# First attention: the mask added to the scores by TensorE in two parts, maxima subtracted by VectorE, the tick table one tick shorter

## The chip, the cores and the metric

The kernel runs on all eight cores of one Trainium2 chip. Each core works on 16 of the 128 sequences, and no core waits for another. The metric is the device time of the slowest core in microseconds (us). Engines are named as in the profile: PE is TensorE (PEld its weight loads), DVE VectorE, ACT ScalarE, POOL GpSimd, SP SyncE.

## What is computed

A decoder of two layers over `x` of 128 sequences x 64 rows x 128 features. Each layer is attention, a second mixing block over a context and a mixture of eight experts, each added to its input after a layer norm. The change touches the first layer's attention only:

```python
scores = jnp.einsum('bhqd,bhkd->bhqk', Q, K) / scale          # 16 heads of 8 features
mask = _tpms_mask(L, phase, threshold, temperature)           # one 64 x 64 mask per head
scores = scores + TPMS_WEIGHT * jnp.log(mask + 1e-06)[None]   # TPMS_WEIGHT = 0.3
attn = jax.nn.softmax(scores, axis=-1)
out = jnp.einsum('bhqk,bhkd->bhqd', attn, V)
out = out.transpose(0, 2, 1, 3).reshape(B, L, H)
return out @ Wo + bo
```

After it come a decayed running sum over the context, multiplied in ("cross" in the kernel), and the experts.

## The kernel before

A core's 1,024 rows are eight tiles of 128 rows (two sequences each), in two halves of four tiles. The scores of a tile are 128 x 1,024 (16 heads x 64 keys) and fill two PSUM banks, `s_ps`, of which there is one set; `scored` and `e` in SBUF have two buffers each.

Each engine has a list of its own, written out by hand. `at_ticks(engine, (start, n, fn), ...)` emits, for tick 0, 1, 2, ..., each stage whose window holds the tick, in the order in which the stages stand in the call: in a tick, stage `fn` handles tile `tick - start`. Engines run their lists in order and wait on semaphores, so the table is an order and no clock. `late(t, fn)` starts at tick t for tiles 0 to 4 and puts tiles 5 to 7 one tick later.

A tile's way: `scores` (PE, tick 0), `add_bias` (DVE, 0: adds the scaled mask out of PSUM into `scored`, then takes the maxima `top` of it), `shift` (POOL, 0: subtracts the maxima in place), `exponentials` (ACT, 1), `turn_weights` (PE transposes, 2), `evacuate_weights` (ACT, 2), `weigh_values` (PE, 3), `normalise` (DVE, 4), `turn_outputs` and `project_outputs` (PE, 4) around `evacuate_outputs` (ACT, 4), `residual` (DVE, 4), then the cross: `cross_invert` (POOL, 4), `normalise_cross` (ACT, 5), `cross` (DVE, 6), `expert_invert` (POOL, 6), `normalise_front` (ACT, 6), `turn_front` (PE, 7), `front` (ACT, 7). Tile i is i ticks later in each. `hidden_products`, the experts' first products, start at tick `BODY` = 11, after `gate_logits`; the first of them needs `front` of tiles 0 to 3 and the output of all eight tiles. Beside this, upper expert weights are parted (`part_up`, ACT and DVE), the second half's keys spread (`spread_keys`), the context scanned (`run_context`, DVE) and turned (`turn_context`, PE), and constants of the second layer combined (`combine`, POOL, ticks 2 to 5).

`stay_busy` is products of a constant tile, `kept.idle`, whose results nothing reads. They stand in `busy_before_turn` (ticks 3 to 9, three or four products ahead of the weight transposes) and `busy_after_scores` (ticks 8 to 10, four). A line of `stay_busy` is L519, as in `pe.matmul(bank[:, into, :], kept.idle[:, :], ...)`; the operands are of the type float32r.

Lines in the profile: L512 scores, L752 and L754 add and maxima, L400 POOL's subtraction, L960 exponential, L536 weight transposes, L965 their evacuation, L547 `weigh_values`, L568 and L574 output transposes and projection, L583 front transpose, L983 and L984 front copies, L988 ScalarE's copy of an upper weights' part, L184 normalisations, L779 residual, L774 VectorE's part of the upper weights, L770 scan, L495 value projection, L919 evacuation of turned rows, L43 to L45 the experts' first products.

Of the kernel before, what the change touches and what calls it, by code (L numbers as in the profile page):

```python
# [6 lines left out]
F32 = mybir.dt.float32  # L7
# [182 lines left out]
def first_layer(nc, io, kept, early):  # L190
# [4 lines left out]
    with phase(nc, "one") as (sb, ps, sem, sems, open_block):  # L195
# [46 lines left out]

        up = sb("up", [P, UP_RING, 4, P])
# [32 lines left out]
        warm_set, warmed, bound_ready, factors_ready, mask_done, bias_ready, xn_dve = sems(  # L276
            "warm_set", "warmed", "bound_ready", "factors_ready", "mask_done", "bias_ready", "xn_dve")
# [4 lines left out]
        s_done, added_bias, topped, shifted_ready, e_ready, pt_done, pt_ready, o_done, inverted, out_ready = sems(  # L282
            "s_done", "added_bias", "topped", "shifted_ready", "e_ready", "pt_done", "pt_ready", "o_done", "inverted", "out_ready")
# [14 lines left out]
        apart_pool, apart_dve, idle_set = sems("apart_pool", "apart_dve", "idle_set")  # L298
# [7 lines left out]
        BODY, LATER, ADD_LATER = 11, 3, 4  # L306
# [67 lines left out]
        def _(pool):  # L374
# [4 lines left out]
            pool.memset(kept.idle[:, :].bitcast(F32), 1.0).then_inc(idle_set, 1)  # L379
# [7 lines left out]
            norm_invert_first(pool)  # L387
            norm_invert(pool, 1)
# [57 lines left out]
            def combine(k):  # L446
# [3 lines left out]
                for n, step_of in enumerate(COMBINED[k]):  # L450
                    if at + n:
# [4 lines left out]
            at_ticks(pool, (7 + JT - 1, 1, lambda _: part_rows(JT - 1)), (6, NT, lambda i: expert_invert(pool, i)),  # L456
                     (2, 1, lambda _: spread_keys(1)), (0, NT, shift),
                     (4, NT, lambda i: cross_invert(pool, i)), *late(7, lambda i: i == JT - 1 or part_rows(i)),
                     *each((3, 6), bias_rows), (BODY + ADD_LATER, 2 * EX - LAST, add), (NEXT, 2, lambda k: next_invert(pool, k)),
# [4 lines left out]
        def _(pe):  # L464
# [34 lines left out]
            def scores(i):  # L499
# [7 lines left out]
                wait(pe, added_bias, i)  # L507
                for b in range(2):
                    at = slice(i * TILE + b * S, i * TILE + (b + 1) * S)
                    for hf in range(2):  # L510
                        rows = slice(hf * S, (hf + 1) * S)
                        last = pe.matmul(s_ps[b * S:(b + 1) * S, hf * ST:(hf + 1) * ST], q_all[rows, at],  # L512
                                         kblock[rows, :, at], start=True, stop=True, tile_position=(hf * S, b * S))
                last.then_inc(s_done, 1)

            def stay_busy(into, count):

                for _ in range(count):
                    pe.matmul(bank[:, into, :], kept.idle[:, :], kept.idle[:, None, :].broadcast_to([P, 4, P]), start=True, stop=True)  # L519

            def busy_before_turn(i):
                pe.wait_ge(pt_ready, i)
                stay_busy(PT_BANK, 3 if i < 5 else 4)

            def busy_after_scores(_):
                pe.wait_ge(added_bias, NT)
# [75 lines left out]
            def hidden_products(m):  # L602
# [5 lines left out]
                if m == 0:  # L608

                    pe.wait_ge(added_bias, NT)  # L610
# [46 lines left out]
            def ask(k):  # L657
# [18 lines left out]
            pe.wait_ge(idle_set, 1)  # L676
# [19 lines left out]
        def _(dve):  # L696
# [36 lines left out]
            def scale_mask():  # L733
                dve.wait_ge(sines, 3)
                dve.tensor_scalar(bias[:, :], bias[:, :], 0.3, None, ALU.mult).then_inc(bias_ready, 1)
# [135 lines left out]
            def queries_next(n):  # L871
# [19 lines left out]
            scale_mask()  # L891
            at_ticks(dve, (4, NT, normalise), *each(LOGITS[:1], route_scores), (BODY, 2 * EX, products), (6, NT, cross), (0, NT, add_bias),
                     (BODY - 3, 3, lambda k: [part_up(UP_RING * k // 3 + n) for n in range(UP_RING // 3)]), (4, NT, residual),
# [8 lines left out]
        def _(act):  # L902
# [50 lines left out]
            def mask_logarithms():  # L953
                act.wait_ge(sines, 2)
                act.activation(bias[:, :], bias[:, :], ACT.Ln, bias=least[:, 0:1]).then_inc(sines, 1)

# [1178 lines left out]
```

## Time and profile before

| | us |
|---|---|
| runs: 388.98, 390.89, 389.9 | median 389.9 |
| profiled execution, whole time | 392.02 |
| its span, slowest core (core 0) | 390.2 |
| spans of the eight cores | 383.3 to 390.2 |
| granted TensorE clock, mean of each core | 0.964 to 0.991 |
| busy on core 0: PE / DVE / ACT / POOL | 344.2 / 273.0 / 219.5 / 166.6 |

The profile is one execution on one core at a time; the views below are of the core that their group names. A row of the timeline gives start, duration, engine, line and operation, written and read tiles, and in brackets how long the engine was idle before and for whom. A granted clock of 1.00 is 2.4 GHz and of 0.50 is 1.2 GHz. Busy times of matmuls overlap: they are pipelined.

### The profile page before, as it was taken

The page shows a single profiled execution, that of the slowest core. Times are in us where ns is not written, and L with a number is a line of the kernel's source. Part 1 is how long each engine was busy: PE and PEld are TensorE (multiplying, and loading weights), DVE is VectorE, ACT ScalarE, POOL GpSimd, SP SyncE. Part 2 cuts the span into 40 slices and gives each one's busy share as a digit, 9 for nine tenths or more (in the row PEclk, how much of TensorE's full clock was granted, in tenths as well). Part 3 has the DMA queues.
Part 4 walks back from the last instruction along what each step waited for, and adds up shares of the span by engine and source line. Part 5 has one row for each costly group of instructions (what it writes and reads, how often), then busy time and mean ns, then how long its engine had stood idle before and what let it go on. Part 6 is the DMA issues. An engine that isn't in the chain of part 4 may idle for free. (4 is left out here: it accounts for less than half of the span.)

```text
span 390.2 us, 9426 instructions; the slowest of 8 cores (383.3 to 390.2 us)
## 1 busy us (share of the span) xinstructions
PE 344.2 (88%) x3627; PEld 270.2 (69%) x3627; DVE 273.0 (70%) x598; ACT 219.5 (56%) x415; POOL 166.6 (43%) x236
## 2 busy tenths in 40 slices
PE   2787979987998999958889988799999999999994
PEld 0344657775886788635677876776777788988884
DVE  4687895659979987548998348959853368565554
ACT  3967655347887679744566854426666454222220
POOL 4439798332633445427955434728932220000000
PEclk9996995899999999998999999899999999999999
DMA  7600000410000000039000003000302010000000
GB/s 183 227 2 1 3 2 2 141 37 3 0 3 0 1 2 1 3 100 279 7 2 3 2 2 111 3 0 4 109 2 55 0 55 1 3 0 29 0 2 28
DMA packets 4670, 13.70 MB, mean 35 GB/s; under 512 B 1289, under 2 KB 1426, under 8 KB 4370
## 3 DMA queue, kind: packets, MB, share of 16 engines
q1 hardware_dynamic: 4626, 13.10, 11.0%
q8 instruction: 29, 0.48, 0.5%
q14 instruction: 15, 0.12, 0.1%
HBM read 12.57 MB, written 0.52 MB: 34 GB/s over the span
## 5 line engine op out<-in xcount | busy, mean ns | idle before, releaser
L1970 ACT ACTIVATE kept_qT<-two_bank 128x512 f32<-128x512 f32 x32 | 19.0, 597 | 45.5 <-PE two_bank L45 45.4
L1803 DVE TENSOR_TENSOR kept_qT<-two_bank,kept_qT 128x512 f32<-128x512 f32 x32 | 21.8, 690 | 21.9 <-PE two_bank L45 19.8
L429 POOL TENSOR_TENSOR kept_x<-one_key_memory,kept_x 128x512 f32<-128x512 f32 x18 | 25.3, 1406 | 26.6 <-ACT one_key_memory L1029 24.5
L43 PE MATMUL one_bank<-kept_xnT_high,one_up_high 128*128 128x512 f32 x72 | 29.7, 412 | 5.5 <-DVE one_key_memory L841 5.3
L841 DVE SCALAR_TENSOR_TENSOR one_key_memory<-one_bank,one_up_b,one_key_memory 128x512 f32<-128x512 f32 x36 | 26.0, 746 | 8.8 <-ACT one_key_memory L1007 8.4
L1628 PEld LDWEIGHTS two_bank<-two_key_memory,kept_qT 128*128 128x128 f32 x256 | 30.6, 192 | 1.4 <-issue 0.3
L1628 PE MATMUL two_bank<-two_key_memory,kept_qT 128*128 128x128 f32 x256 | 31.2, 275 | 0.2 <-DVE kept_x L1816 0.2
L1007 ACT ACTIVATE one_key_memory<-one_bank,one_up_b 128x512 f32<-128x512 f32 x36 | 24.4, 693 | 12.0 <-PE one_bank L45 9.1
L45 PE MATMUL one_bank<-kept_xnT_high,one_up_low 128*128 128x512 f32 x72 | 28.2, 392 | 0.0
L44 PE MATMUL one_bank<-kept_xnT_low,one_up_high 128*128 128x512 f32 x72 | 28.1, 391 | 0.0
L43 PE MATMUL two_bank<-kept_xnT_high,two_up_high 128*128 128x512 f32 x64 | 26.6, 415 | 0.0
L45 PE MATMUL two_bank<-kept_xnT_high,two_up_low 128*128 128x512 f32 x64 | 25.2, 393 | 0.0
L44 PE MATMUL two_bank<-kept_xnT_low,two_up_high 128*128 128x512 f32 x64 | 25.0, 391 | 0.0
L1029 ACT ACTIVATE one_key_memory<-one_bank,one_cw 128x128 f32<-128x128 f32 x64 | 18.2, 375 | 5.8 <-PE one_bank L639 5.6
L1306 POOL TENSOR_TENSOR two_scored<-two_scored,two_top 128x1024 f32<-128x1024 f32 x8 | 15.2, 1903 | 11.8 <-DVE two_top L1673 11.6
L43 PEld LDWEIGHTS one_bank<-kept_xnT_high,one_up_high 128*128 128x128 f32 x72 | 13.5, 188 | 9.2 <-issue 6.8
L639 PEld LDWEIGHTS one_bank<-one_down_memory,one_key_memory 128*128 128x128 f32 x144 | 18.0, 191 | 2.5 <-issue 0.8
L400 POOL TENSOR_TENSOR early_scored<-early_scored,one_top 128x1024 f32<-128x1024 f32 x8 | 15.3, 1916 | 10.2 <-DVE one_top L754 10.0
L1338 POOL TENSOR_TENSOR two_e<-two_e,two_inv 128x1024 f32<-128x1024 f32 x8 | 15.2, 1905 | 10.3 <-DVE two_inv L1743 10.3
L519 PE MATMUL one_bank<-kept_idle 128*128 128x512 f32 x56 | 19.4, 477 | 0.0
L1331 POOL TENSOR_TENSOR two_scored<-two_scored,two_top 128x1024 f32<-128x1024 f32 x8 | 15.2, 1905 | 9.4 <-DVE two_top L1736 9.2
L1816 DVE SCALAR_TENSOR_TENSOR kept_x<-two_bank,two_cw,kept_x 128x128 f32<-128x128 f32 x64 | 17.9, 342 | 1.9 <-PE two_bank L1628 1.6
(327 smaller groups left out, 939.8 us busy)
## 6 DMA issues: line engine op xcount, KB each, us to landing
one_up<-in_up SPq DMA_DIRECT2D x3, 768.0 KB, 8.7
two_ao_memory<-in_up SPq DMA_DIRECT2D x4, 512.0 KB, 4.8
two_wout<-in_xout SPq DMA_DIRECT2D x1, 1024.0 KB, 12.5
two_key_memory<-in_down SPq DMA_DIRECT2D x1, 1024.0 KB, 5.9
kept_latent_w<-in_latent_w SPq DMA_DIRECT2D x1, 576.0 KB, 8.3
one_down_memory<-in_down SPq DMA_DIRECT2D x1, 576.0 KB, 5.2
kept_x<-in_x SPq DMA_DIRECT2D x2, 256.0 KB, 5.8
one_r_memory<-in_ctxT SPq DMA_DIRECT2D x1, 512.0 KB, 8.5
```

Source lines behind the costliest of these rows:

```text
L43: pe.matmul(out, w_high, m_high, start=True, stop=False)
L44: pe.matmul(out, w_high, m_low, start=False, stop=False)
L45: return pe.matmul(out, w_low, m_high, start=False, stop=True)
L429: pool.tensor_tensor(rows, weighed[:, n % RING], rows, ALU.add).then_inc(added, 1)
L519: pe.matmul(bank[:, into, :], kept.idle[:, :], kept.idle[:, None, :].broadcast_to([P, 4, P]), start=True, stop=True)
L639: last = pe.matmul(bank[:, EXPERT_BANK + n % 2, at], hidden[:, m % R, at], down[:, y, :], start=True, stop=True)
L841: dve.scalar_tensor_tensor(out=prod[:, m % R, hf, :], in0=bank[:, H_BANK + 2 * hf + 1, :], scalar=up_b[:, ei, 2 * hf + 1:2 * hf + 2], in1= ...
L1007: act.activation(first[:, m % R, hf, :], bank[:, H_BANK + 2 * hf, :], ACT.Identity, bias=up_b[:, ei, 2 * hf:2 * hf + 1]).then_inc(first_re ...
L1029: last = act.activation(weighed[:, n % RING, j, :], product[:, j, :], ACT.Copy, scale=cw[:, s * JT + j, y:y + 1])
L1628: last = pe.matmul(bank[:, EXPERT_BANK + m % 2, at], hidden[:, m % RING, c, at], down[:, m % E, c, :], start=(c == 0), stop=(c == 1))
L1803: dve.tensor_tensor(hidden[:, m % RING, hf, :], bank[:, H_BANK + 2 * hf + 1, :], first[:, m % RING, hf, :], ALU.mult)\
L1970: act.activation(first[:, m % RING, hf, :], bank[:, H_BANK + 2 * hf, :], ACT.Silu).then_inc(first_ready, 1)
```

## The change

The scaled mask is parted into a high part of float32r (`mask_high`, ScalarE: copy with scale 0.3) and the rest (`mask_low`, VectorE). For each tile TensorE adds both to the scores in PSUM, as products with the identity `kept.same`, four products of 512 columns. VectorE takes the maxima from PSUM and subtracts them on the way out of PSUM; POOL's subtraction, VectorE's add and its scaling of the mask go. Scores of the next tile wait for the subtraction (`shifted_ready`) instead of the add. `busy_before_turn` goes, and `busy_after_scores` stands ahead of the transposes in ticks 8 and 9. All stages from `turn_weights` on move up by one tick, `BODY` to 10; `exponentials` stay at tick 1. In ScalarE's list `evacuate_weights` goes behind the front copies and the normalisations. TensorE's projections of both halves' values come in tick 0. `kept.idle` (ones) becomes `kept.same` (the identity), copied by POOL once the weights are there; the fillers use it.

```diff
-        BODY, LATER, ADD_LATER = 11, 3, 4
+        BODY, LATER, ADD_LATER = 10, 3, 4
...
-            pool.memset(kept.idle[:, :].bitcast(F32), 1.0).then_inc(idle_set, 1)
...
             norm_invert_first(pool)
+            pool.wait_ge(project_in, 16)
+            pool.tensor_copy(kept.same[:, :], ident).then_inc(same_set, 1)
             norm_invert(pool, 1)
...
-            def shift(i):
-                pool.wait_ge(topped, i + 1)
-                apart(pool, apart_pool)
-                pool.tensor_tensor(by_head(scored[:, i % 2, :]), by_head(scored[:, i % 2, :]),
-                                   top[:, i % 2, :, None].broadcast_to([P, H, S]), ALU.subtract).then_inc(shifted_ready, 1)
...
-                wait(pe, added_bias, i)
+                if i == 0:
+                    pe.wait_ge(same_set, 1)
+                wait(pe, shifted_ready, i)
...
-                                         kblock[rows, :, at], start=True, stop=True, tile_position=(hf * S, b * S))
+                                         kblock[rows, :, at], start=True, stop=False, tile_position=(hf * S, b * S))
+                if i == 0:
+                    pe.wait_ge(mask_parted_low, 1)
+                for hf in range(2):
+                    columns = slice(hf * ST, (hf + 1) * ST)
+                    pe.matmul(s_ps[:, columns], kept.same[:, :], mask_high[:, columns], start=False, stop=False)
+                    last = pe.matmul(s_ps[:, columns], kept.same[:, :], mask_low[:, columns], start=False, stop=True)
                 last.then_inc(s_done, 1)
...
-            def busy_before_turn(i):
-                pe.wait_ge(pt_ready, i)
-                stay_busy(PT_BANK, 3 if i < 5 else 4)
...
-            at_ticks(pe, (0, NT, scores), (0, 1, lambda _: project_keys(1)), (0, 2, project_values), (1, 1, lambda _: project_queries(1)),
-                     (0, 1, bias_row), *each(LOGITS[:1], gate_logits),
-                     (BODY, 2 * EX, hidden_products),
-                     (3, NT - 1, lambda k: busy_before_turn(k + 1)),
-                     (4, JT, turn_outputs), (2, NT, turn_weights), (4 + JT, JT, lambda k: turn_outputs(JT + k)),
-                     (4, NT, project_outputs), (3, NT, weigh_values), *late(7, turn_front), (2, 2, turn_context),
+            at_ticks(pe, (0, NT, scores), (0, 1, lambda _: project_keys(1)), (0, 1, lambda _: [project_values(s) for s in range(2)]),
+                     (1, 1, lambda _: project_queries(1)), (1, 1, bias_row), *each(LOGITS[:1], gate_logits),
+                     (BODY, 2 * EX, hidden_products), (NT, BODY - NT, busy_after_scores),
+                     (3, JT, turn_outputs), (1, NT, turn_weights), (3 + JT, JT, lambda k: turn_outputs(JT + k)),
+                     (3, NT, project_outputs), (2, NT, weigh_values), *late(6, turn_front), (2, 2, turn_context),
...
-            def add_bias(i):
+            def shift(i):
                 dve.wait_ge(s_done, i + 1)
-                if i == 0:
-                    dve.wait_ge(bias_ready, 1)
+                dve.tensor_reduce(top[:, i % 2, :], by_head(s_ps), axis=AX.X, op=ALU.max).then_inc(topped, 1)
+                dve.wait_ge(topped, i + 1)
                 wait(dve, e_ready, i - 1)
-                dve.tensor_tensor(scored[:, i % 2, :], s_ps, bias[:, :], ALU.add).then_inc(added_bias, 1)
-                dve.wait_ge(added_bias, i + 1)
-                dve.tensor_reduce(top[:, i % 2, :], by_head(scored[:, i % 2, :]), axis=AX.X, op=ALU.max).then_inc(topped, 1)
+                dve.tensor_tensor(by_head(scored[:, i % 2, :]), by_head(s_ps), top[:, i % 2, :, None].broadcast_to([P, H, S]), ALU.subtract)\
+                    .then_inc(shifted_ready, 1)
...
-                     (0, 1, lambda _: keys(1)), (0, 1, lambda _: values(0)), (1, NT - 1, exponentials), (1, 1, lambda _: queries(1)),
-                     (1, 1, lambda _: values(1)),
-                     (4, NT, evacuate_outputs), (2, NT, evacuate_weights), (NT, 1, lambda _: exponentials(NT - 1)),
-                     (2, 1, lambda _: spread_keys(1)), (0, 2, square_context), (2, 2, evacuate_context), *late(7, front),
-                     (3, UP_RING, part_up), (BODY + 1, EX - UP_RING, lambda k: part_up(UP_RING + k)), (5, NT, normalise_cross),
-                     *late(6, normalise_front), *each(LOGITS[1:], lambda _: route_exponentials(1), 1), *each(MIX, evacuate_mix),
+                     (0, 1, lambda _: keys(1)), (0, 2, values), (1, NT, exponentials), (1, 1, lambda _: queries(1)),
+                     (3, NT, evacuate_outputs),
+                     (2, 1, lambda _: spread_keys(1)), (0, 2, square_context), (2, 2, evacuate_context), *late(6, front),
+                     (3, UP_RING, part_up), (BODY + 1, EX - UP_RING, lambda k: part_up(UP_RING + k)), (4, NT, normalise_cross),
+                     *late(5, normalise_front), (1, NT, evacuate_weights), *each(LOGITS[1:], lambda _: route_exponentials(1), 1), *each(MIX, evacuate_mix),
...
+            def part_mask():
+                act.wait_ge(sines, 3)
+                act.activation(mask_high[:, :], bias[:, :], ACT.Copy, scale=0.3).then_inc(mask_parted_high, 1)
```

VectorE's `part_mask` (one `scalar_tensor_tensor`: mask times 0.3 less the high part) stands where `scale_mask` stood, ScalarE's ahead of the second `evacuate_rows`; VectorE's and POOL's lists move up by one tick in the same way, with no other change of order.

## Rows read from the trace of the kernel before

**Rows 1.** Spans of the cores: us from first to last instruction, mean granted clock.

```profile
core 0: 390.2 us, clock 0.964
...
core 3: 383.5 us, clock 0.988
```

**Rows 2.** Single lines, core 0, then core 3: duration ns min/median/max, first and last start.

```profile
L43 PE MATMUL one_bank<-kept_xnT_high,one_up_high x72: 387/389/500, 79.9 to 156.0; 128*128 128x512 f32 x72
...
L43 PE MATMUL one_bank<-kept_xnT_high,one_up_high x72: 387/389/632, 73.7 to 151.3; 128*128 128x512 f32 x72
...
L512 PE MATMUL one_bank<-one_key_memory,early_q_all x64: 589/600/640, 17.8 to 50.4; 64*64 64x512 f32 x64
```

**Rows 3.** Timeline of core 0, start of the attention: start, us, engine, line, tiles, [idle].

```profile
11.87 0.20 POOL L152 TENSOR_SCALAR one_ln_spread<-one_ln_moments 128x4 f32<-128x4 f32 x1 [2.90 <-DVE one_ln_moments L143]
...
17.25 0.60 ACT L919 ACTIVATE early_pt_memory<-one_bank 128x512 f32<-128x512 f32 x1
...
18.15 1.09 PE L512 MATMUL one_bank<-one_key_memory,early_q_all 64*64 64x512 f32 x8 [0.94 <-DVE one_key_memory L744]
...
20.23 1.15 PE L495 MATMUL one_bank<-one_project_w,early_pt_memory 128*64 128x64 f32 x32
...
23.45 1.50 DVE L770 TENSOR_TENSOR_SCAN one_r_memory<-one_decay,one_r_memory 128x512 f32<-128x512 f32 x1 [1.67 <-ACT one_r_memory L969]
...
27.59 2.88 DVE L770 TENSOR_TENSOR_SCAN one_r_memory<-one_decay,one_r_memory 128x512 f32<-128x512 f32 x1
...
31.64 1.98 PE L512 MATMUL one_bank<-one_key_memory,early_q_all 64*64 64x512 f32 x8 [2.98 <-DVE early_scored L752]
...
38.76 1.09 PE L512 MATMUL one_bank<-one_key_memory,early_q_all 64*64 64x512 f32 x8
```

**Rows 4.** Timeline of core 5, TensorE in one steady tick.

```profile
46.76 1.09 PE L512 MATMUL one_bank<-one_key_memory,early_q_all 64*64 64x512 f32 x8
...
47.78 0.96 PE L519 MATMUL one_bank<-kept_idle 128*128 128x512 f32 x3
...
51.38 1.09 PE L512 MATMUL one_bank<-one_key_memory,early_q_all 64*64 64x512 f32 x8
```

**Rows 5.** Stretches of core 0: busy us (count) per engine, granted clock, DMA share, GB/s.

```profile
56.00:58.00 2.00, 0.77 (x14) 0.65 (x15) 1.79 (x5) 2.00 (x3) 1.80 (x4) 1.00 0.00 0
...
66.00:68.00 2.00, 2.00 (x13) 1.67 (x11) 0.55 (x2) 1.23 (x4) 1.27 (x3) 0.50 0.00 0
```

**Rows 6.** Tile early_scored, core 0: duration ns min/median/max of each instruction.

```profile
L752 DVE TENSOR_TENSOR early_scored<-one_bank,early_bias x8: 1192/1225/1227, 19.3 to 56.6; 128x1024 f32<-128x1024 f32 x8
L754 DVE TENSOR_REDUCE one_top<-early_scored x8: 1220/1220/1220, 20.6 to 57.9; 128x16 f32<-128x1024 f32 x8
L400 POOL TENSOR_TENSOR early_scored<-early_scored,one_top x8: 1902/1904/1969, 22.0 to 59.7; 128x1024 f32<-128x1024 f32 x8
L960 ACT ACTIVATE early_e<-early_scored x8: 1052/1058/1060, 23.9 to 64.5; 128x1024 f32<-128x1024 f32 x8
```

**Rows 7.** Timeline of core 5, VectorE from a residual to the next weights' part.

```profile
63.28 0.28 DVE L779 TENSOR_TENSOR kept_x<-one_bank,kept_x 128x128 f32<-128x128 f32 x1
...
65.79 1.26 DVE L774 TENSOR_TENSOR one_up_low<-one_up,one_up_high 128x512 fp32r<-128x512 f32 x2
```

**Rows 8.** Timeline of core 5, from a front transpose through ScalarE's next steps.

```profile
58.18 0.33 PE L583 MATMUL one_bank<-one_project_w,one_r_memory 128*128 128x128 f32 x1
...
58.88 0.63 ACT L988 ACTIVATE one_up_high<-one_up 128x512 fp32r<-128x512 f32 x1
...
59.40 0.49 ACT L184 ACTIVATE one_r_memory<-kept_x,one_cln_shift,one_cln_rstd 128x128 f32<-128x128 f32 x1
...
59.79 0.48 ACT L184 ACTIVATE one_r_memory<-kept_x,one_eln_shift,one_eln_rstd 128x128 f32<-128x128 f32 x1
...
60.63 1.02 ACT L965 ACTIVATE early_pt_memory<-one_bank 128x1024 f32<-128x1024 f32 x1
...
61.54 1.06 ACT L960 ACTIVATE early_e<-early_scored 128x1024 f32<-128x1024 f32 x1
```

More of the change, by code:

```diff
@@ L241, in first_layer @@
         decay, rT = sb("decay", [P, ST]), sb("rT", [P, NT, D])
+        mask_high, mask_low = (sb(n, [P, HK], F32R) for n in ("mask_high", "mask_low"))
         up = sb("up", [P, UP_RING, 4, P])
@@ L275, in first_layer @@
         step, angles_done, sines, cleared = sems("step", "angles_done", "sines", "cleared")
-        warm_set, warmed, bound_ready, factors_ready, mask_done, bias_ready, xn_dve = sems(
-            "warm_set", "warmed", "bound_ready", "factors_ready", "mask_done", "bias_ready", "xn_dve")
+        warm_set, warmed, bound_ready, factors_ready, mask_done, mask_parted_high, mask_parted_low, xn_dve = sems(
+            "warm_set", "warmed", "bound_ready", "factors_ready", "mask_done", "mask_parted_high", "mask_parted_low", "xn_dve")
         xn_ready, t_done, xnT_ready, q_done, q_ready, k_done, k_ready, v_done, values_ready, spread_dve, spread_act, \
@@ L297, in first_layer @@
                 "next_rows", "next_keys_done", "next_keys", "ask_done", "ask_act", "ask_dve")
-        apart_pool, apart_dve, idle_set = sems("apart_pool", "apart_dve", "idle_set")
+        apart_pool, apart_dve, same_set = sems("apart_pool", "apart_dve", "same_set")
         block = open_block()
@@ L455, in _ @@
             spread_keys(0)
[L456 to L459, printed above, removed]
+            at_ticks(pool, (6 + JT - 1, 1, lambda _: part_rows(JT - 1)), (5, NT, lambda i: expert_invert(pool, i)),
+                     (2, 1, lambda _: spread_keys(1)),
+                     (3, NT, lambda i: cross_invert(pool, i)), *late(6, lambda i: i == JT - 1 or part_rows(i)),
+                     *each((2, 5), bias_rows), (BODY + ADD_LATER, 2 * EX - LAST, add), (NEXT, 2, lambda k: next_invert(pool, k)),
                      (COMBINE, len(COMBINED), combine))
@@ L518, in stay_busy @@
                 for _ in range(count):
-                    pe.matmul(bank[:, into, :], kept.idle[:, :], kept.idle[:, None, :].broadcast_to([P, 4, P]), start=True, stop=True)
-            def busy_before_turn(i):
-                pe.wait_ge(pt_ready, i)
-                stay_busy(PT_BANK, 3 if i < 5 else 4)
+                    pe.matmul(bank[:, into, :], kept.same[:, :], kept.same[:, None, :].broadcast_to([P, 4, P]), start=True, stop=True)
             def busy_after_scores(_):
-                pe.wait_ge(added_bias, NT)
+                pe.wait_ge(shifted_ready, NT)
                 stay_busy(S_BANK, 4)
@@ L608, in hidden_products @@
                 if m == 0:
-                    pe.wait_ge(added_bias, NT)
+                    pe.wait_ge(shifted_ready, NT)
                     pe.wait_ge(pt_ready, NT)
@@ L731, in temperature @@
                 dve.tensor_scalar(bound[:, :], thr, inv_t[:, 0:1], -1.0, ALU.mult, ALU.mult).then_inc(bound_ready, 1)
-            def scale_mask():
-                dve.wait_ge(sines, 3)
-                dve.tensor_scalar(bias[:, :], bias[:, :], 0.3, None, ALU.mult).then_inc(bias_ready, 1)
+            def part_mask():
+                dve.wait_ge(mask_parted_high, 1)
+                dve.scalar_tensor_tensor(out=mask_low[:, :], in0=bias[:, :], scalar=0.3, in1=mask_high[:, :].bitcast(F32),
+                                         op0=ALU.mult, op1=ALU.subtract).then_inc(mask_parted_low, 1)
             def keys(s):
@@ L890, in _ @@
             spread_keys(0)
-            scale_mask()
-            at_ticks(dve, (4, NT, normalise), *each(LOGITS[:1], route_scores), (BODY, 2 * EX, products), (6, NT, cross), (0, NT, add_bias),
-                     (BODY - 3, 3, lambda k: [part_up(UP_RING * k // 3 + n) for n in range(UP_RING // 3)]), (4, NT, residual),
+            part_mask()
+            at_ticks(dve, (3, NT, normalise), *each(LOGITS[:1], route_scores), (BODY, 2 * EX, products), (5, NT, cross), (0, NT, shift),
+                     (BODY - 3, 3, lambda k: [part_up(UP_RING * k // 3 + n) for n in range(UP_RING // 3)]), (3, NT, residual),
                      (2, 1, lambda _: spread_keys(1)), (1, 1, bias_row), (0, 2, run_context),
@@ L955, in mask_logarithms, with part_mask @@
                 act.activation(bias[:, :], bias[:, :], ACT.Ln, bias=least[:, 0:1]).then_inc(sines, 1)
+            def part_mask():
+                act.wait_ge(sines, 3)
+                act.activation(mask_high[:, :], bias[:, :], ACT.Copy, scale=0.3).then_inc(mask_parted_high, 1)
             def exponentials(i):
@@ L1064, in _ @@
             spread_keys(0)
+            part_mask()
             evacuate_rows(1)
@@ L1351, in stay_busy @@
                 for _ in range(count):
-                    pe.matmul(bank[:, into, :], kept.idle[:, :], kept.idle[:, None, :].broadcast_to([P, 4, P]), start=True, stop=True)
+                    pe.matmul(bank[:, into, :], kept.same[:, :], kept.same[:, None, :].broadcast_to([P, 4, P]), start=True, stop=True)
             def busy_before_turn(i):
@@ L2007, in build @@
         kept.latent_w, kept.mean, kept.sums = (keep(n, [P, w]) for n, w in (("latent_w", 2 * S + H * S), ("mean", S), ("sums", H * S // 2)))
-        kept.idle = keep("idle", [P, P], F32R)
+        kept.same = keep("same", [P, P], F32R)
         with ExitStack() as attention:
```

5 lines of the change are left out of this document (2 added, 3 removed).

## The prediction

> **What bounds the kernel now.** I read the spans of the cores first, then where each core's first expert product starts, then the timeline and the stretches of core 0 with their granted clock, last the single steps of the first attention. The chain of work that ended last reaches back only into the second layer, so it doesn't help here. Core 0 sets the time with 390.2 us, core 3 needs 383.5 [rows 1]. The first expert product starts at 79.9 on core 0 and at 73.7 on core 3 [rows 2], so what follows takes 310.3 and 309.8: the same. The change edits only what lies ahead of that product, so the forecast is the moment at which it starts. The 6.2 us between the two cores are TensorE's clock. Core 0 waits 2.98 ahead of tile 3's scores, which then take 1.98 instead of 1.09, and its next scores start 7.1 later [rows 3], where an undisturbed tick takes 4.6 [rows 4]: 2.5 lost. From 56 to 58 TensorE is idle for 1.23 of 2.00 us, and later the granted clock is 0.50, the level of 1.2 GHz, still so at 66 to 68 [rows 5]. Set to core 0's first scores (18.15 against 17.8 [rows 2, 3]), core 3's 73.7 would be 74.05; of core 0's 5.85 above that, 2.5 are the early stretch and 3.35 the late one.
>
> In a steady tick TensorE is the bound: from 46.76 to 51.38, 4.62, it goes from scores through fillers, transposes and products to the next scores nearly without a pause [rows 4]. The scores' own path per tile is add 1.225, maxima 1.220, POOL's subtraction 1.904, exponential 1.058 [rows 6], spread over three ticks: POOL's 1.9 lies on no tick's bound.
>
> **First tile.** The mask's scaling leaves VectorE. ScalarE makes the high part, 1.06 by the exponential's form [rows 6], in the place where it turned to the second rows' copy at 17.25 [rows 3]: ready at 18.3. VectorE's low part has two full-width sources; I take 1.2, as the add [rows 6]: ready at 19.6. Four mask products follow; three fillers of their form take 0.96 [rows 4], so four about 1.2 with their tail. Scores 0 are complete at 20.75, not at 19.24 (18.15 + 1.09): 1.5 late. Queued behind TensorE's new wait are the second half's keys and both value projections, 1.15 each [rows 3], one of which moves up a tick; behind ScalarE's 1.06 the row copy and the exponential's table load. The copy of the identity falls into 2.90 of POOL's idle time [rows 3] and costs nothing while the weights come before its end.
>
> **A steady tick.** TensorE loses the fillers (0.96) and gains the masks: 2.21 from the scores' start to their completion, 4.85 for the tick. VectorE reads the sums at once: maxima 1.22 and subtraction 1.22, both from PSUM, 2.48 with gaps. Scores i+1 wait for the subtraction now instead of the add, since the banks are single: 2.21 + 0.07 + 2.48 + 0.05 = 4.81 per tile, a ring that was 2.4 before (1.09 + 1.225 + gaps) and so hidden. From tick 5 on VectorE has 2.51 of residual, normalising and cross work [rows 7] beside 2.4 of the shift: 4.9. So a tick is 4.8 to 4.9 against 4.6.
>
> No row shows a reduction of 1,024 elements out of PSUM. From below: 1.220, as from SBUF; from above: 1.225, as the add that does read PSUM [rows 6]. I take 1.22; over eight tiles the ends are 0.04 apart. The rows of add and maxima differ by 0.005 whatever their source. The Trainium skill (VectorE: DVE Perf Modes, section on the TRN2 errata) gives a VectorE pass a fixed 120 cycles with a PSUM source and 58 with an SBUF one; by that, an estimate from the page, each maximum would be 0.065 dearer and the time some 0.45 longer. The trace speaks against it.
>
> **Early ticks, by hand.** Scores start at 18.15; 23.8 (the 1.5 and one more value projection); 29.05 (VectorE's first scan, 1.50 [rows 3], stands between the first two shifts); 33.9 (the ring of 4.81); 39.25 (the context transposes end TensorE's tick); 44.9 (ScalarE waits for those, with the weights' evacuation and the exponential behind it); 49.7 (4.85); 54.6. Undisturbed before: 17.8 to 50.4 for the last product of tile 7 on core 3 [rows 2], so about 50.2 for its first with core 0's start. The front is 4.4 later. TensorE's wait ahead of tile 3's scores goes from 2.98 to under 1, as its tick before is filled by masks and by products that come a tick sooner: I expect the early low stretch gone, worth 2.5 on core 0.
>
> **The tail.** One tick fewer follows, but each holds more. In ScalarE's new list the weights' evacuation stands behind the front copies, and these wait for the front transpose, TensorE's last step of a tick. Behind the evacuation comes the next exponential, and TensorE's next weight transposes wait for that. From the end of a front transpose, 58.51: front copies 0.37, an upper part's copy 0.52, two normalisations 0.39 each, evacuation 0.91 to the next start, exponential 1.06 [rows 8]: 3.64. TensorE's part up to the next front transpose is 2.8 (the tick of 4.62 less 1.82, scores with fillers [rows 4]), 0.33 for that transpose [rows 8] and about 0.2 of waiting for the outputs' evacuation, which comes behind the weight transposes now: 3.3. So ticks 7 and 8 are a ring TensorE - ScalarE - TensorE of 7.0 each, not 4 to 5. Tick 9 has no exponential; it and the gate's logits take 6.15 (1.67 to ScalarE's evacuation, 1.2 for it and the outputs, 1.8 for products and front transpose, 1.5 for front copies and logits). The first front transpose ends at 54.7, as the eighth scores start; POOL's last combining step may hold one normalisation for 0.3. Sum: 54.7 + 0.3 + 7.0 + 7.0 + 6.1 = 75.1 at full clock, against 74.05. What is shed (eight POOL passes of 1.9, a tick) is given back by the S banks' ring, 4.4, and by the tail's.
>
> **Clock in the tail.** TensorE idles for about 1.5 in tick 7 (3.64 less 2.2 of scores), 2.5 in tick 8 (less 1.2 of fillers) and 1.7 in tick 9: as much as the 1.23 that came before the late fall [rows 5], and more. A tail tick at the lower level costs 2.8 of TensorE's work times 0.82 (1.98 for 1.09 [rows 3]), 2.2, all of it on the ring. I take two ticks at that level, 4.4, where core 0 lost 3.35: the product starts at 79.5, not at 79.9. The profiled execution took 392.0 around its span of 390.2, 2.1 above the median of the runs, 389.9. 0.4 less is 391.6 on its scale and **389.5** on the median's.
>
> **Rivals.** (1) Faster: the tail keeps its clock. For it: core 3's 73.7 shows that a tail of the old kind can pass nearly undisturbed [rows 2], and masks keep TensorE busier up to tick 7. Then 75.1, perhaps 76.3 for a core with later scores: 3.6 to 4.8 less, 386. (2) Slower: the tail's ring runs wholly at the lower level, 2.2 + 2.2 in ticks 7 and 8, 1.3 in tick 9 and 0.9 at the logits, 6.6; and VectorE's two scans meet POOL's key spreading and row bias, which now start at once (2.88 beside a POOL pass, 1.50 alone [rows 3]): one such, 1.4. That is 83.1, 3.2 later: 393. It decides from 4.8 lost in the tail, where the gain is gone; 6.7 make it slower by half a per cent. (3) The masks don't run at the fillers' rate, being added onto sums: at the scores' 1.09 each they add 3.4 per tile, 24 over seven ticks: 413. Against it: both operands have the fillers' type and shape.
>
> **How the numbers follow.** Forecast 0.40, faster 0.33, slower 0.25, slow masks 0.02. Half a per cent, 1.95 us, is about what a measurement of this kernel can tell from no change; the forecast's own range is 388 to 391.8. The range reaches to both first rivals, with 0.5 to 1 for the rounding of the early table: 385.5 to 394.0. Outside lie the slow masks and the far ends of the two. Faster 0.33, same 0.40, slower 0.27.
>
> **What would show it.** Scores 4.8 to 4.9 apart from tile 5 on; VectorE's two passes at 1.22; front transposes 7 us apart in ticks 7 and 8, with ScalarE's exponential as the releaser of TensorE's weight transposes; no low clock from 30 to 40; the first expert product near 79 on the slowest core and 310 behind it as before. I am wrong if a pass from PSUM is dearer, if ScalarE's list doesn't hold the exponential back in the tail, if the remainder moves, or if the clock falls where I hold TensorE to be busy.

## The result and the profile after

The changed kernel takes 401.1 us (median) against 390.9 for the kernel before, measured beside it: a ratio of 1.0257 with a 95% interval of 1.0215 to 1.0299. It is slower by some 10 us where 389.5 was forecast and 394.0 was the upper end of the range. Ratios, here and below, leave out executions in which one die ran disturbed.

The profiled execution took 400.85. Spans of its slowest and fastest core, as in [rows 1]:

```profile
core 1: 399.1 us, clock 0.941
...
core 7: 389.5 us, clock 0.973
```

The first expert product on these two cores, and the scores on core 1, as in [rows 2] (duration ns min/median/max, first and last start):

```profile
L43 PE MATMUL one_bank<-kept_xnT_high,one_up_high x72: 387/390/774, 84.0 to 162.4; 128*128 128x512 f32 x72
...
L510 PE MATMUL one_bank<-one_key_memory,early_q_all x64: 589/640/1113, 17.7 to 54.8; 64*64 64x512 f32 x64
...
L43 PE MATMUL one_bank<-kept_xnT_high,one_up_high x72: 387/393/500, 79.4 to 155.4; 128*128 128x512 f32 x72
```

The last scores start where the forecast put them, the product comes at 84.0 and not at 79.5, and behind it core 1 needs 315.1, core 7 310.1. Stretches of core 1, as in [rows 5] (busy us of PE, PEld, DVE, ACT and POOL, then the granted clock):

```profile
32.00:34.00 2.00, 1.93 (x42) 1.54 (x44) 1.97 (x3) 1.53 (x4) 0.68 (x1) 1.00 0.00 0
56.00:58.00 2.00, 0.54 (x3) 0.10 (x1) 1.80 (x4) 1.30 (x3) 1.63 (x6) 1.00 0.00 0
66.00:68.00 2.00, 0.38 (x1) 0.00 (x0) 1.70 (x6) 2.00 (x4) 0.43 (x1) 0.50 0.00 0
...
82.00:84.00 2.00, 2.00 (x10) 1.87 (x9) 0.00 (x0) 0.49 (x1) 1.57 (x6) 0.50 0.00 0
86.00:88.00 2.00, 2.00 (x6) 1.53 (x5) 0.75 (x1) 0.43 (x1) 0.00 (x0) 0.50 0.00 0
```

The early low stretch of [rows 3] is gone. In the tail the granted clock falls between 57 and 62 on all eight cores and stays at 0.50 (1.2 GHz) for 17 to 31 us; on cores 0, 1, 2 and 6 it is back only at 89, in the experts. Before, seven of eight cores fell there too, but came back within 4 us, only core 0 not [rows 5]; four were low once more, for 3 to 7 us, from 74 to 78 on. The tail of core 1, TensorE, then ScalarE with POOL's step that it waited for, then VectorE's last step of normalising (start, us; in brackets the idle time and for whom):

```profile
54.33 1.09 PE L510 MATMUL one_bank<-one_key_memory,early_q_all 64*64 64x512 f32 x8
...
59.09 1.97 PE L536 MATMUL one_bank<-one_project_w,early_e 128*128 128x128 f32 x8 [2.56 <-ACT early_e L962]
...
64.20 0.48 PE L583 MATMUL one_bank<-one_project_w,one_r_memory 128*128 128x128 f32 x1
...
68.35 1.97 PE L536 MATMUL one_bank<-one_project_w,early_e 128*128 128x128 f32 x8 [1.96 <-ACT early_e L962]
...
73.45 0.48 PE L583 MATMUL one_bank<-one_project_w,one_r_memory 128*128 128x128 f32 x1
73.58 3.76 PE L523 MATMUL one_bank<-kept_same 128*128 128x512 f32 x8
77.14 0.41 PE L568 MATMUL one_bank<-one_project_w,early_angle_memory 128*128 128x128 f32 x1
...
82.46 1.71 PE L593 MATMUL one_bank<-one_gate,kept_xnT 128*128 128x8 f32 x8
...
56.70 0.49 ACT L184 ACTIVATE one_r_memory<-kept_x,one_eln_shift,one_eln_rstd 128x128 f32<-128x128 f32 x1 [1.14 <-POOL one_eln_shift L155]
...
52.89 2.36 POOL L440 TENSOR_TENSOR kept_latent_w<-kept_latent_w 128x1024 f32<-128x1024 f32 x1
...
73.86 0.29 DVE L758 TENSOR_TENSOR early_angle_memory<-one_bank,one_inv 128x128 f32<-128x128 f32 x1
```

TensorE waits 2.56 and 1.96 for the exponential (L962), as the forecast's ring has it; the weight transposes behind each wait take 1.97 where 1.04 was usual. In tick 9 the idle-time matmuls (L523) are themselves in the way: the outputs were normalised at 74.15 (L758), but their transposes (L568) stood behind eight of these, 0.43 apart, until 77.14. VectorE's two passes, as in [rows 6]:

```profile
L748 DVE TENSOR_REDUCE one_top<-one_bank x8: 1193/1225/1226, 21.5 to 56.8; 128x16 f32<-128x1024 f32 x8
...
L751 DVE TENSOR_TENSOR early_scored<-one_bank,one_top x8: 1224/1225/1225, 22.7 to 58.0; 128x1024 f32<-128x1024 f32 x8
```

### The profile page after: what moved, and what is told of

It reads as the page before. It is cut to its first block and busy times, and to the rows that moved or that the text cites. A ratio compares the mean times of both kernels' runs of the same rounds, so it can differ in the third digit from the quotient of the medians.

```text
span 399.1 us, 9434 instructions; the slowest of 8 cores (389.5 to 399.1 us)
## 1 busy us (share of the span) xinstructions
PE 354.5 (89%) x3639; PEld 278.5 (70%) x3639; DVE 268.7 (67%) x598; ACT 220.0 (55%) x416; POOL 151.1 (38%) x228
## 5 line engine op out<-in xcount | busy, mean ns | idle before, releaser
L639 PE MATMUL one_bank<-one_down_memory,one_key_memory 128*128 128x128 f32 x144 | 19.0, 277 | 0.0
L1580 PEld LDWEIGHTS two_bank<-two_wout,two_oT_memory 128*64 128x64 f32 x256 | 13.9, 137 | 3.6 <-issue 3.3
```

Source lines behind the costliest of these rows:

```text
L639: last = pe.matmul(bank[:, EXPERT_BANK + n % 2, at], hidden[:, m % R, at], down[:, y, :], start=True, stop=True)
```

## The experiments

Theory A says that TensorE's waits lost the clock, theory B that the ring through ScalarE is long at any clock. The removed idle-time matmuls and the order of ScalarE's and TensorE's lists are then taken apart. Ratios are to the kernel before on the same chip; "product" is the start of the first expert product, lowest to highest of the eight cores (before: 73.6 to 79.9; after: 79.4 to 84.1). Added lines shift the numbers: the same steps are found by their tiles. The diffs show only those parts of functions and lists that change.

**1. Every wait of the tail filled (e1).**

```diff
+            def busy_in_tail(k):
+                pe.wait_ge(shifted_ready, NT)
+                stay_busy(S_BANK, (14, 8)[k])
+            def busy_before_last_turns(_):
+                pe.wait_ge(aoT_ready, 4)
+                stay_busy(T_BANK, 10)
-  (BODY, 2 * EX, hidden_products), (NT, BODY - NT, busy_after_scores),
+  (BODY, 2 * EX, hidden_products), (NT, BODY - NT, busy_in_tail),
-  (3, JT, turn_outputs), (1, NT, turn_weights),
+  (3, JT, turn_outputs), (7, 1, busy_before_last_turns), (1, NT, turn_weights),
```

> The changed kernel with more idle-time matmuls on TensorE at the end of the first attention: ten ahead of the last but one turn of the weights (tick 7), fourteen in place of four at the start of tick 8, eight in place of four at the start of tick 9. If waiting TensorE is what lost the clock (theory A), these fill waits of 2.56 and 1.96 us: the granted clock stays at 1.00 or falls for 3 to 5 us only, the first expert product starts at 75 to 78, the remainder is back at 310, and the time is 386 to 390. If the ring through ScalarE is long at any clock (theory B), the clock may stay but the first product still starts at 80 or later and the time is 395 or more. If the clock falls anyhow, every matmul added costs 0.5 us of TensorE where it doesn't lie in a wait, and the time is 401 to 408.

Ratio 1.0009 (0.9986 to 1.0033), product 74.9 to 77.2, no low clock on any core from 24 to 100 us. The clock row of the page (slowest core, each digit a fortieth of the span), after and then e1:

```profile
PEclk9999995559999999999968999999999999999998
```

```profile
PEclk9989999999999999977999999999999999999999
```

Twenty-four added matmuls take some 9.7 us off (1.0257 to 1.0009). Theory A holds, and B does not explain the loss: the ring is as long as forecast (the front transposes of e1's core 1 at 61.86 and 68.90, 7.04 apart, section 5), and yet the time is that of the kernel before. At full clock the product stands near where the sum without clock had it, 75.1 (75.3 by the cores' median). The median of 391.7 us lies above A's 386 to 390: behind the product the cores need 310.2 to 313.6.

**2. The change's own removal undone (e6), and its two halves (e11, e12).** The idle-time matmuls ahead of the weight transposes are put back: all 24 in ticks 2 to 8 (e6), the eight of ticks 7 and 8 alone (e11: `(7, 2, lambda k: busy_before_turn(k + 6))`), the sixteen of ticks 2 to 6 alone (e12: `(2, 5, ...)`).

```diff
+            def busy_before_turn(i):
+                pe.wait_ge(pt_ready, i)
+                stay_busy(PT_BANK, 3 if i < 5 else 4)
+  (2, NT - 1, lambda k: busy_before_turn(k + 1)),
   (3, JT, turn_outputs), (1, NT, turn_weights),
```

> The changed kernel with the three or four idle-time matmuls ahead of each turn of the weights put back in the places of before: the undoing of that part alone. If their removal is the cause (theory A in its simple form), the time is 389 to 392 and the first product at 75 to 78. If the new waits of the ring are the cause and these matmuls only fill a part of them (0.7 to 1 us of 2.6 and 2.0 us), the clock still falls at 57 to 60 on most cores but comes back earlier, product at 77 to 81, time 393 to 398. If they lie on the path, each tick from 2 on is longer by up to 0.96 us, and the time is 398 to 405.

> Of the idle-time matmuls that the change takes out ahead of the weight transposes, only those of the two ticks behind the last scores are put back: four each in ticks 7 and 8, eight in all. If the clock is lost by TensorE's waits in the tail and nothing ahead of it matters, this gives what putting all of them back gave: 391.5 to 394, first product at 75 to 80, the low stretch 2 to 6 us long and not before 62. If the ones in the ticks ahead count too (the chip looks back over them), the clock falls at 57 to 60 as in the change, and the time is 396 to 401.

> The counterpart: only the idle-time matmuls of ticks 2 to 6 are put back (sixteen), none in ticks 7 and 8. If the tail's waits alone lose the clock, it falls at 57 to 60 on all cores and stays low to 75 or later, the scores come some 0.7 us later at tile 7, and the time is 399 to 403. If those of the earlier ticks hold it, the low stretch is shorter than 8 us, and the time is 392 to 396.

All back: 1.0035 (1.0011 to 1.0058), product 75.5 to 80.3, four cores low for 3 to 7 us from 66 on. Ticks 7 and 8 alone: 1.0017 (0.9995 to 1.0039), product 74.7 to 78.3, seven cores low for 3 to 4 us. Ticks 2 to 6 alone: 1.0166 (1.0130 to 1.0202), product 77.7 to 82.6, all cores low, for 7 to 27 us. Core 7 of e11, then core 7 of e12, the stretches' granted clock third from the end:

```profile
60.00:62.00 2.00, 2.00 (x11) 1.75 (x9) 0.85 (x2) 0.00 (x0) 0.90 (x1) 0.50 0.00 0
66.00:68.00 2.00, 0.76 (x3) 0.67 (x4) 1.79 (x6) 2.00 (x3) 0.52 (x2) 1.00 0.00 0
```

```profile
66.00:68.00 2.00, 1.04 (x5) 1.04 (x6) 1.16 (x2) 0.91 (x1) 1.57 (x3) 0.50 0.00 0
78.00:80.00 2.00, 2.00 (x25) 1.86 (x24) 0.73 (x3) 0.39 (x3) 0.00 (x0) 0.50 0.00 0
```

So eight matmuls, 1.9 us of TensorE's time at full clock and nearly all of it in waits, are worth 2.4%: they prevent the fall on one core only, but the clock is back within 4 us. Those ahead of the last scores count less but not nothing: e12 falls later than the change (at 60 to 68) and gains 0.9% on it, between its two expectations. e11 fits its first one but for the fall, which comes at 58 to 59 on four cores. e6 lies between its first two: its median is 392.4, and the clock falls later than the second has it and on half of the cores. Its core 1 kept the clock up to 100 and gives the ring at full clock:

```profile
54.81 0.33 PE L587 MATMUL one_bank<-one_project_w,one_r_memory 128*128 128x128 f32 x1
...
57.87 1.20 PE L523 MATMUL one_bank<-kept_same 128*128 128x512 f32 x4 [0.58 <-ACT early_pt_memory L972]
...
61.88 0.33 PE L587 MATMUL one_bank<-one_project_w,one_r_memory 128*128 128x128 f32 x1
...
64.94 1.20 PE L523 MATMUL one_bank<-kept_same 128*128 128x512 f32 x4 [1.79 <-ACT early_pt_memory L972]
...
68.95 0.33 PE L587 MATMUL one_bank<-one_project_w,one_r_memory 128*128 128x128 f32 x1
...
75.54 0.48 PE L43 MATMUL one_bank<-kept_xnT_high,one_up_high 128*128 128x512 f32 x1
```

7.07 and 7.07 from front transpose to front transpose, then 6.59 to the product: the forecast's 7.0, 7.0 and 6.15 with 0.33 for the transpose. A wait of 1.79 is still there.

**3. One wait filled (e8).** Of e1, only the ten matmuls of tick 7:

```diff
-  (3, JT, turn_outputs), (1, NT, turn_weights),
+  (3, JT, turn_outputs), (7, 1, busy_before_last_turns), (1, NT, turn_weights),
```

> The changed kernel with ten idle-time matmuls in one place alone, ahead of the last but one turn of the weights (tick 7, a wait of 2.56 us); ticks 8 and 9 as in the change. If that wait is where the clock is lost, this is worth nearly all of what filling every wait gave: product at 75 to 78, time 390 to 393. If each of the ring's waits can lose it, the clock falls one tick later (63 to 66 us) and stays low to 80 or later: product at 79 to 82, time 395 to 399.

1.0067 (1.0040 to 1.0095), product 76.9 to 80.9. The clock stays through tick 7 and falls at 64 to 67 on all cores, for 7 to 10 us. The time (median 393.5) is just above the first outcome's, the mechanism is the second's: each wait of the ring can lose the clock, and one that comes a tick later costs less.

**4. The ring itself (e2, e3).** e2 moves the weights' evacuation right behind that of the outputs in ScalarE's list, e3 the front transposes to the head of TensorE's tick:

```diff
-  (3, NT, evacuate_outputs),
+  (3, NT, evacuate_outputs), (1, NT, evacuate_weights),
...
-  *late(5, normalise_front), (1, NT, evacuate_weights),
+  *late(5, normalise_front),
```

```diff
-  (NT, BODY - NT, busy_after_scores),
+  (NT, BODY - NT, busy_after_scores), *late(6, turn_front),
...
-  (2, NT, weigh_values), *late(6, turn_front), (2, 2, turn_context),
+  (2, NT, weigh_values), (2, 2, turn_context),
```

> The changed kernel with one step moved on ScalarE: the evacuation of the turned weights stands behind that of the outputs and no longer behind the front copies, so the ring TensorE to ScalarE to TensorE is shorter by one evacuation (0.9 us) a tick in ticks 7 to 9. Theory B (the ring sets the tail): first expert product earlier by 2 to 3 us, time 398 to 399 with the clock as low as now, less if TensorE's shorter waits give the clock back. Theory A alone: the clock stays low to 85 or later and the time is within 1.5 us of 401. The two add up only if the clock comes back before 75 on most cores: then 390 to 393.

> The changed kernel with one step moved on TensorE: the front transposes stand at the head of a tick, ahead of the turns of outputs and weights, and no longer at its end. ScalarE's front copies then no longer wait for the end of TensorE's tick, so the ring is broken and not only shortened. Theory B: the fronts of ticks 7 to 9 come 3 to 4 us earlier each, the last one at 74 to 76 even at the low clock, first expert product at 76 to 78, time 391 to 394; at full clock 386 to 388. Theory A alone: TensorE still waits as long for its weights, the clock is as low as now, and the time is 398 to 402.

e2: 1.0094 (1.0057 to 1.0131), product 73.5 to 78.9, seven cores low for 7 to 17 us. Its core 3 kept the clock: front transposes 6.12 apart (60.81 and 66.93), 0.95 less than the 7.07 of e6, one evacuation. e3: 1.0020 (0.9989 to 1.0052), product 72.0 to 76.8, six cores low for 7 to 10 us. Core 1 of e3 kept it:

```profile
58.06 1.09 PE L536 MATMUL one_bank<-one_project_w,early_e 128*128 128x128 f32 x8 [1.53 <-ACT early_e L962]
...
62.12 0.27 PE L583 MATMUL one_bank<-one_project_w,one_r_memory 128*128 128x128 f32 x1
63.10 1.09 PE L536 MATMUL one_bank<-one_project_w,early_e 128*128 128x128 f32 x8 [0.71 <-ACT early_e L962]
...
72.14 0.49 PE L43 MATMUL one_bank<-kept_xnT_high,one_up_high 128*128 128x512 f32 x1
```

The waits go from 2.56 and 1.96 to 1.53 and 0.71. A shorter ring comes with two gains: its own length, and a clock that is back sooner (low for 7 to 17 and 7 to 10 us, after 17 to 31). That TensorE's shorter waits bring it back fits this, but was not tested by itself. Neither theory stands alone; both edits gave more than A alone would allow, 6 and 9 us, and both leave low stretches that the filled kernel hasn't. e2's time, some 395, lies below what B gives with a clock as low as before and above what both theories give together; e3's is the one that B gives with a low clock.

**5. The kernel before, without and with more idle-time matmuls (e4, e7).** e4, then e7:

```diff
-  (3, NT - 1, lambda k: busy_before_turn(k + 1)),
```

```diff
-                stay_busy(PT_BANK, 3 if i < 5 else 4)
+                stay_busy(PT_BANK, (3, 3, 3, 3, 3, 12, 6, 4)[i])
-                stay_busy(S_BANK, 4)
+                stay_busy(S_BANK, 6)
+            def busy_before_third_scores(_):
+                pe.wait_ge(xnT_ready, 2)
+                stay_busy(T_BANK, 10)
+  (1, 1, busy_before_third_scores)
```

> The kernel before without the three or four idle-time matmuls ahead of each turn of the weights (one of the things that the change takes out), everything else as before. If these alone held the clock (theory A in its simple form), the clock falls in the tail on all cores to 75 or later as in the changed kernel, the first product starts at 80 to 84 and the time is 396 to 401. If the clock hangs on the longer waits that the change brought in the tail, the time is 389 to 392 here and the low stretches are those of before.

> The kernel before with its own waits of TensorE filled: ten idle-time matmuls at the end of tick 1 (ahead of scores 2, a wait of 2.9 us), twelve in place of three ahead of the turn in tick 7 and six for four in tick 8 (a wait of 2.0 us behind them), six for four at the end of ticks 8 to 10. It is the counterpart of the changed kernel with filled waits: both at full clock, so the difference of the two is the change without the clock. If the change costs 1 us at full clock as the sum had it, the product stands at 73.6 to 74.2 on all eight cores here (75.0 to 77.2 there) and the time is 387.5 to 390. If before loses nothing by its short stretches, the time is 390.5 to 392.

e4: 1.0037 (1.0006 to 1.0067), product 75.3 to 80.4, all cores low in the tail for 10 to 27 us, six of them early as well. The clock is that of the first expectation, the time nearly that of the second. So the removal alone costs the old order 1.5 us, not 10: it takes the new order's waits with it to lose that much. The clock is low for longer all the same; the time shows little of it as the slowest core of the kernel before, core 0, had been low for 7 and 14 us itself. e7: 0.9921 (0.9896 to 0.9947), product 72.7 to 75.1, full clock from 24 to 100. The kernel before lost 3 us to its own short stretches. Against e7, e1 is the change without the clock: 1.0009 to 0.9921, some 3 us dearer, the product 1.7 later by the cores' medians (75.3 to 73.6), where the sum had 1.05. Both numbers hold what idle-time matmuls on the path cost on either side. Core 1 of e7, then of e1:

```profile
17.82 1.09 PE L512 MATMUL one_bank<-one_key_memory,early_q_all 64*64 64x512 f32 x8 [0.90 <-DVE one_key_memory L748]
...
49.88 1.09 PE L512 MATMUL one_bank<-one_key_memory,early_q_all 64*64 64x512 f32 x8
...
72.71 0.48 PE L43 MATMUL one_bank<-kept_xnT_high,one_up_high 128*128 128x512 f32 x1
```

```profile
18.57 1.09 PE L510 MATMUL one_bank<-one_key_memory,early_q_all 64*64 64x512 f32 x8 [1.34 <-DVE one_key_memory L751]
...
54.06 1.09 PE L510 MATMUL one_bank<-one_key_memory,early_q_all 64*64 64x512 f32 x8
...
61.86 0.33 PE L591 MATMUL one_bank<-one_project_w,one_r_memory 128*128 128x128 f32 x1
...
68.90 0.33 PE L591 MATMUL one_bank<-one_project_w,one_r_memory 128*128 128x128 f32 x1
...
75.83 0.48 PE L43 MATMUL one_bank<-kept_xnT_high,one_up_high 128*128 128x512 f32 x1
```

From first to last scores 32.06 in e7 and 35.49 in e1, 3.43 lost by the banks' ring and the first tile; from there to the product 22.83 and 21.77, 1.06 won.

**6. Cures together (e5, e9, e10).** e5 is e3 with the ten matmuls of tick 7. e9 takes two of these and the second place of `busy_after_scores` out again. In the changed kernel that stage stands twice in TensorE's list, ahead of the turns and still at the list's end, so ticks 8 and 9 hold four at each end; the text ahead of the prediction speaks of the first place only. e10 gives e7 the order of e3 and one place of four behind the scores. The edits, against e3, e5 and e7:

```diff
+  (7, 1, busy_before_last_turns),
```

```diff
-                stay_busy(T_BANK, 10)
+                stay_busy(T_BANK, 8)
...
-  (ASK, 2, lambda k: [ask(2 * k + n) for n in range(2)]), (NT, BODY - NT, busy_after_scores))
+  (ASK, 2, lambda k: [ask(2 * k + n) for n in range(2)]))
```

```diff
-                stay_busy(S_BANK, 6)
+                stay_busy(S_BANK, 4)
...
+  *late(7, turn_front), (3, NT - 1, lambda k: busy_before_turn(k + 1)),
...
-  (3, NT, weigh_values), *late(7, turn_front),
+  (3, NT, weigh_values),
...
-  (NT, BODY - NT, busy_after_scores)
+  (NT + 1, 1, busy_after_scores)
```

> The changed kernel with both cures: front transposes at the head of TensorE's tick, and ten idle-time matmuls ahead of the last but one turn of the weights (tick 7), where TensorE otherwise waits 0.6 and 1.5 us. If ring and clock are the two causes and independent, all cores do what the one undisturbed core did with the fronts first (product at 72.1 us): 71.9 to 72.5 on all eight, clock 1.00 throughout, time 385 to 388, 1 to 1.5% under the kernel before. If the clock still falls at the later waits of 0.4 to 0.7 us (ticks 8 and 9), the product stands at 74 to 77 on some cores and the time is 390 to 393, no better than with the fronts first alone.

> The changed kernel with the fronts first and filled waits, but with fewer idle-time matmuls: eight for ten in tick 7 (0.6 us of the ten stood on the path), and none at the end of ticks 8 and 9 (1.0 us at each place, both ahead of work that was ready). If the clock holds with these, the first product starts 2 us earlier, at 70.3 to 71.8 on all cores, and the time is 386.5 to 387.5. If they were needed for the clock, it falls in tick 9 or in the first expert products, 0.23 us a product dearer, product at 71 to 76 and the time is 388 to 394.

> The kernel before with the same cures: filled waits as in its filled form, the front transposes at the head of TensorE's tick, and only four idle-time matmuls behind the scores, at the end of tick 9. It asks whether mask products and VectorE's subtraction are worth anything once clock and order are taken out on both sides. If the change is worth a tick less, this stays 1 us or more behind the cured changed kernel: 388 to 389.5. If the banks' ring and the first tile give all of it back (score starts 4 us later at the eighth tile), this is as fast or faster: product at 70 to 72, 386 to 387.5.

e5: 0.9926 (0.9900 to 0.9952), the changed kernel made faster than before, product 72.5 to 74.3 (up to 2 us later than expected, and the median of 389.1 a microsecond), full clock from 24 to 100; spans of its slowest and fastest core:

```profile
core 0: 385.0 us, clock 0.994
...
core 2: 382.7 us, clock 0.994
```

Still no better than e7, which keeps the old attention. e9: 0.9991 (0.9962 to 1.0019). The product comes at 71.7 to 73.6, but on five cores the clock falls between 70 and 73 and the experts' first products run at 0.50, so the remainder is 311.3 to 315.3 on all but one core, where e5 had 309.8 to 310.8. Core 7 of e9 waits for VectorE where the matmuls stood:

```profile
71.92 1.84 PE L597 MATMUL one_bank<-one_gate,kept_xnT 128*128 128x8 f32 x8 [1.48 <-DVE early_angle_memory L762]
```

e10: 1.0220 (1.0156 to 1.0285), product 78.7 to 83.0, outside both expectations, so it says nothing of what mask products and subtraction are worth. In the old order the front transpose at the head of a tick waits for a normalisation that stands behind POOL's subtraction and combining (core 1, TensorE, ScalarE, POOL):

```profile
53.10 0.48 PE L587 MATMUL one_bank<-one_project_w,one_r_memory 128*128 128x128 f32 x1 [1.61 <-ACT one_r_memory L184]
...
52.56 0.49 ACT L184 ACTIVATE one_r_memory<-kept_x,one_eln_shift,one_eln_rstd 128x128 f32<-128x128 f32 x1 [1.85 <-POOL one_eln_shift L155]
...
48.89 2.36 POOL L444 TENSOR_TENSOR kept_latent_w<-kept_latent_w 128x1024 f32<-128x1024 f32 x1
```

Everything behind the transpose waits with it, first the twelve idle-time matmuls of tick 7 (53.23 to 57.75), and the clock falls. What of the loss is the wait and what these matmuls, the runs don't take apart.

## Why the prediction was wrong

**First tile and ticks: right, in part by luck.** Scores started at 24.22, 29.09, 33.90, 39.25, 44.67, 49.46 and 54.33 on core 1, forecast 23.8, 29.05, 33.9, 39.25, 44.9, 49.7 and 54.6. Two errors of the start go against each other: the first scores came at 17.68, not at 18.15, and the first tile took 6.54, not 5.65, as its scores ran at the slow rate (1.99 for 1.09), though the row of that stretch grants 1.00. Core 1 of e6, with the same start and 1.09, has the second scores at 23.12. No low clock from 30 to 40. The slow-masks rival fell: mask products start 0.23 apart (L517 at 55.68, L516 behind it at 55.91, and so on).

**VectorE's passes: right.** Maxima out of PSUM took 1.225, the bound from above and 0.005 over those from SBUF [rows 6]. The Trainium skill (VectorE: DVE Perf Modes, section on the TRN2 errata) would have had 0.065; the measurement decides against it.

**The tail's ring: right in size at full clock** (section 2), but for POOL. Its combining step held ScalarE's normalisation for 1.14 (after, L184), not 0.3, so TensorE's wait in tick 7 was 2.56, not 1.5.

**Clock in the tail: the step that failed.** "I take two ticks at that level, 4.4." The price of a low tick was right: tick 8 took 9.25 from front transpose to front transpose, forecast 9.2 (2.8 times 0.82 is 2.3, where the sum has 2.2). The count was wrong: core 1 was low from 58.5 to 89.3, in TensorE's work of ticks 7, 8 and 9, the logits and the first nine expert products. From the first front transpose's end (54.18, 0.5 earlier than forecast) core 1 needed 10.5 to the next, 1.0 over the 9.5 of the sum, most of it POOL's hold; then 9.25; then from 73.93 to the product 10.1 instead of 6.15, since tick 9 and the logits ran at 0.50 too. Some 1.7 of these 3.9, an estimate from the rows, are idle-time matmuls at twice their length: ScalarE sat idle for 0.99 until L568 came out from behind the eight at 73.58, and the logits' products (82.46) follow the front copy by 1.0, behind four more, where e6's core 1 has 0.3. The forecast had no term for that. 1.0 + 3.9 less 0.5 is 4.4 of the 4.5 missed.

**"What follows takes 310": failed with it.** It was read from two cores; the eight of the kernel before have 309.6 to 312.4. On the four cores whose clock came back last it took 313.0 to 315.1. On core 1 nine products and three idle-time matmuls start 0.43 apart until 89.3, not 0.23: 2.4 lost. The rest of core 1's excess lies in the second layer: there it alone is at 0.50 from 202 to 213, and goes from 2.9 ahead of core 2 to 1.5 behind it (scores of that layer, L1247, at 191.63 to 194.51 and at 220.34 to 218.82). Why its clock fell there stays open. 4.5 and 4.8 are the 9.3 between 391.6 and 400.85.

Behind both stands one omission. I counted the removal of the idle-time matmuls as 0.96 won per tick and then took the length of the low stretch from core 0 of the kernel before, whose tail still had them. Section 2 shows that eight of them in ticks 7 and 8 decide. The second rival (the ring wholly low, 83.1) named the mechanism and missed by 1, in part by luck: 1.4 of it is a scan that meets POOL's work, where the two scans took 1.23 and 1.22, and it has no idle-time matmuls at twice their length. It stopped the low clock at the product, and with it came 393.

Nor does half of the low time size this: the Trainium skill (TensorE: Matmul & The Clock Gate, section Terms) prices low time at one half of its length. Core 1 was low for 31 us, by that, an estimate from the page, 15. It lost 10.6 against the same core of e1, by the first product behind the low stretch (the tenth, 89.28 to 78.67). Part of the low time was waiting, as from 66 to 68 (TensorE busy for 0.38 of 2.00).

## What to carry to other kernels

Matmuls that compute nothing, in a wait, aren't idle weight: before taking them out, find which wait they fill and what clock the work behind it gets. The cost of a low clock is a price times a length; take the length from a stretch that has the same waits and the same filling, or carry both lengths in the range. At the lower level idle-time matmuls take twice as long, so that some which lay in a wait come to stand on the path. Compare two orders at equal clock (both filled) before judging either: here that turned a loss of 10 us into one of 3, and showed that the kernel before had 3 to win without any change of its attention.

## What was unexpected

The low level can last through busy work. On core 1 of the changed kernel TensorE was busy without a pause from 78.65 (L547) on, each stretch of 2 us from 78 to 88 at 2.00, and the granted clock was 0.50 until 89; on core 3 it came back between 78 and 80, after 6 us at 2.00 (72 to 78). What ran there on core 1 were products with the values, idle-time matmuls, the logits' and the first expert products. Why the clock came back so much later on core 1, the runs don't show.
